# One decoder kernel on one core: feed-forward attention's preamble with one root for two norms, its convolution on TensorE, queries and keys projected transposed, and value copies moved between engines

## The chip, the core and the metric
One core of a Trainium2 chip runs the whole program. Its engines work side by side and are called as in the trace: PE (TensorE, matrix multiplication), DVE (VectorE), ACT (ScalarE), POOL (GpSimd) and SP, which issues transfers. The metric is the device time of one execution in microseconds (us), as a median of runs.

## What is computed
A decoder of four layers over 32 sequences of 64 tokens with 128 features, float32. Each layer adds three things to x: an attention, a cross-attention and a feed-forward part, each behind a layer norm. The change lies mostly in layer 1, whose feed-forward part is itself an attention followed by a mixture of experts, and its input is normed twice in a row:

```python
def _attn(x, ln_w, ln_b, conv_w, attn_w, proj_w, n_head):   # in _L1_ffn_ref, 16 heads
    h = _layernorm(x, ln_w, ln_b)
    hc = jnp.transpose(h, (0, 2, 1))
    hc = jnp.pad(hc, ((0, 0), (0, 0), (2, 0)))
    hc = jax.lax.conv_general_dilated(hc, conv_w, window_strides=(1,), padding='VALID', ..., feature_group_count=C)
    h = jnp.transpose(hc, (0, 2, 1))
    qkv = h @ attn_w
    q, k, v = jnp.split(qkv, 3, axis=-1)
    ...
    q = q * cos + _rotate_half(q) * sin
    k = k * cos + _rotate_half(k) * sin
    scores = jnp.einsum('bqhd,bkhd->bhqk', q, k) / jnp.sqrt(jnp.float32(D))
    scores = jnp.where(causal, scores, jnp.float32(-1e+30))
    p = jax.nn.softmax(scores, axis=-1)
    y = jnp.einsum('bhqk,bkhd->bqhd', p, v).reshape(B, T, C)
    return y @ proj_w
...
x = x + _attn(x, ln1_w, ln1_b, conv_w, attn_w, proj_w, n_head)
...
x = x + _L1_attn_ref(_layernorm(x, axis=-1), L1_attn_Wq, ..., L1_attn_gamma)
x = x + _L1_xattn_ref(_layernorm(x, axis=-1), ctx_1024, ...)
x = x + _L1_ffn_ref(_layernorm(x, axis=-1), L1_ffn_ln1_w, ...)
```

The convolution is causal with three taps, one filter per feature. Layer 1's own attention weighs its masked scores with powers of a decay in place of a softmax. Layer 3's attention has 16 heads of 64 with rotary tables and a bias on q, k and v; its output is `y @ W_out.T + b_out`.

## The kernel before
The tokens lie as 16 tiles of 128 tokens (two sequences each) on 128 partitions; x stays in SBUF as `x_all`. The program is a row of stages. Layer 0 takes the first 257 us of the span. Stage **d1** (layer 1's attention l1a, cross-attention l1x, feed-forward attention l1f, and the norm l1m in front of its experts) runs in two rounds, 257 to 447 and 447 to 632. The experts of layer 1 (m1) follow until 728, stage d2 (layer 2) until 870, its experts (m2) until 990, stage **d3** (layer 3's attention l3a and cross-attention l3x) in four rounds until 1412, and layer 3's experts to the end.

In d1 a round has four **streams** of 256 tokens (two tiles). Each engine's program of a stream is a generator; at each `yield` the next stream's turn comes (`take_turns`). So an engine does step 1 of streams 0, 1, 2, 3, then step 2 of the four, and so on; order within an engine is fixed, and an instruction that waits holds up all that stand behind it. `ROUND_STEPS` says how many steps a round has before the next may follow. Streams 0 and 1 have tiles of their own (`xn`, `xnT`, `t_a`, `t_b`, `mT`, `hpad`); streams 2 and 3 have them cut out of large buffers, which the trace shows as `region_a`, `region_b`, `region_c`. In d3 a round has two streams; a round's heads are worked in two halves of eight (`hh` 0 and 1), the second some steps behind the first.

PSUM is handed out as eight banks in turn: PE claims a bank (`D_.claim`), fills it (`D_.fill`), a reader takes it (`D_.take`) and gives it back (`D_.done`). `turn` transposes on PE. `full` is one matmul of 128 by 128 with 256 columns; each float32 matmul shows as two instructions in the trace (x4 is two matmuls).

A norm: DVE takes statistics (`norm_stats`, L1519 and L1523), POOL adds epsilon and raises to the power -0.5 (`root`, L2425 and L2427), DVE scales (`norm_scale`, L1529).

The l1f preamble, per stream:
- DVE scales x to `y_g` (kept for the residual), takes statistics of `y_g`, POOL takes the second root, DVE scales `y_g` to `xn`.
- PE turns `xn`; ACT copies it to `hpad` (two leading zeros per sequence) with weight and bias of the norm.
- DVE makes the convolution, three passes of 256 columns over `hpad` (L1989, L1991, L1993) into `xnT`, and signals READY.
- PE multiplies `xnT` by the joint weights of q and k (`f1qk`), tokens on partitions, into one bank.
- DVE turns them by the rotary tables: two multiplies by cosine over 256 columns, four quarter multiplies by sine, one add over 512 columns (L2001, L2002, L2003, L2008). It signals READY again. Then it copies the values (L1885).
- PE transposes the turned k and q. ACT copies k four times under head masks (`masked`, L1194) and q four times with the rows of a head group (`grouped`, L1203), and PE makes the scores of eight heads at a time from these (first and second head steps).
- The softmax: DVE adds the mask (L1925) and takes the maximum (L1928), POOL subtracts it (L2474), ACT takes the exponential (L1184), PE turns the result, and so on.

In l1a, ACT makes the four masked q and four grouped k with bias; DVE copies the values with bias (L1887), adds the output bias to x (L1913), and makes the product of scores with the decay table (L1958).

In d3, DVE works the rotary products (L2136, POOL adds them, L2516) and copies the values from PSUM with their bias (L2147) between its last rotary product and its first softmax step.

## Time and profile before

| | |
|---|---|
| median of 3 runs | 1539.92 us (1532.82 to 1543.68) |
| profiled execution | 1536.41 us, span 1534.6 us |
| PE busy | 1080.6 us (70%) |
| DVE busy | 930.6 us (61%) |
| ACT busy | 509.3 us (33%) |
| POOL busy | 436.4 us (28%) |
| chain that ended last | PE 48%, DVE 29%, DMA 6%, ACT 6%, POOL 5% |

The span in 40 slices, busy tenths (9 is 90% or more), and TensorE's granted clock in tenths of full speed:

```profile
PE   3826533894888949567476388499899898897661
DVE  5685877566756666412686211287797796886611
ACT  2233533471634607122221155213315125024020
POOL 2020012041412414200415500385251350431213
PEclk8556665996869969679676599799999999898576
```

A slice is 38 us. l1f's preamble lies in the tenth slice (345 to 384) and, for the second round, in the fifteenth; PE and its clock are low there. The rows further down are of three kinds. A row of the timeline has the start in us, the length in us, engine, line, operation, what is written and read, shapes, and how many instructions are taken together; in brackets stands the idle time before it and what ended it. A row by line and form has busy time and mean ns of one. A row of windows has a stretch and what each engine was busy in it.

### The profile page before, as it was taken

The page shows a single profiled execution, that of the slowest core. Times are in us where ns is not written, and L with a number is a line of the kernel's source. Part 1 is how long each engine was busy: PE and PEld are TensorE (multiplying, and loading weights), DVE is VectorE, ACT ScalarE, POOL GpSimd, SP SyncE. Part 2 cuts the span into 40 slices and gives each one's busy share as a digit, 9 for nine tenths or more (in the row PEclk, how much of TensorE's full clock was granted, in tenths as well). Part 3 has the DMA queues.
Part 4 walks back from the last instruction along what each step waited for, and adds up shares of the span by engine and source line. Part 5 has one row for each costly group of instructions (what it writes and reads, how often), then busy time and mean ns, then how long its engine had stood idle before and what let it go on. Part 6 is the DMA issues. An engine that isn't in the chain of part 4 may idle for free.

```text
span 1534.6 us, 26854 instructions
## 1 busy us (share of the span) xinstructions
PE 1080.6 (70%) x10287; PEld 881.2 (57%) x10287; DVE 930.6 (61%) x2482; ACT 509.3 (33%) x1117; POOL 436.4 (28%) x575
## 2 busy tenths in 40 slices
PE   3826533894888949567476388499899898897661
PEld 2615412763677636567365377477677676685451
DVE  5685877566756666412686211287797796886611
ACT  2233533471634607122221155213315125024020
POOL 2020012041412414200415500385251350431213
PEclk8556665996869969679676599799999999898576
DMA  9000100000000000066100288200000000002053
GB/s 312 22 15 1 33 3 8 2 16 0 2 1 12 19 1 2 29 242 205 37 7 21 103 258 275 87 19 21 8 1 8 1 2 9 1 21 91 14 147 87
DMA packets 66285, 82.20 MB, mean 54 GB/s; under 512 B 17704, under 2 KB 53232, under 8 KB 65904
## 3 DMA queue, kind: packets, MB, share of 16 engines
q1 hardware_dynamic: 62064, 72.09, 15.0%
q0 software_dynamic: 4096, 8.40, 1.9%
q8 instruction: 84, 1.38, 0.4%
q14 instruction: 41, 0.34, 0.1%
HBM read 65.13 MB, written 15.34 MB: 52 GB/s over the span
## 4 chain that ended last, share of the span: by engine, by line
PE 48%; DVE 29%; DMA 6%; ACT 6%; POOL 5%; issue 5%; SPq 1%; DVEq 0%; POOLq 0%; ACTq 0%
PE psum L562 39%; PE psum L566 9%; DMA region_a<-e_dram 4%; DVE stats L1519 2%; DVE region_b L2147 1%; POOL sorted_dram L2539 1%; DVE soft L1925 1%; DVE mx L1928 1%; DVE region_b L1519 1%; POOL sorted_dram L2597 1%; DVE mv L1523 1%; ACT mT L1194 1%; POOL region_a L2601 1%; ACT region_b L1194 1%; ACT t_b L1203 1%
## 5 line engine op out<-in xcount | busy, mean ns | idle before, releaser
L562 PE MATMUL psum<-xnT,wd 128*128 128x256 f32 x568 | 150.1, 418 | 6.0 <-DVE soft L1925 4.5
L562 PEld LDWEIGHTS psum<-xnT,wd 128*128 128x128 f32 x568 | 114.1, 209 | 27.5 <-DVE soft L1925 8.1
L2425 POOL TENSOR_TENSOR veps<-mv,eps 128x2 f32<-128x2 f32 (+1 forms) x60 | 12.2, 203 | 404.2 <-DVE mv L1523 404.0
L566 PE MATMUL psum<-consts,xn 128*128 128x128 f32 x88 | 25.8, 403 | 143.0 <-DVE xn L1529 142.4
L1184 ACT ACTIVATE soft<-soft 128x512 f32<-128x512 f32 (+1 forms) x110 | 67.0, 616 | 168.7 <-POOL soft L2474 144.5
L2474 POOL TENSOR_TENSOR soft<-soft,mx 128x512 f32<-128x512 f32 x64 | 66.7, 1043 | 147.6 <-DVE mx L1928 147.6
L562 PE MATMUL psum<-region_b,region_a 128*128 128x128 f32 (+1 forms) x696 | 94.1, 295 | 16.2 <-DMA region_a<-e_dram 15.1
L2516 POOL TENSOR_TENSOR region_b<-t_a,t_b 128x256 f32<-128x256 f32 x128 | 92.3, 728 | 39.4 <-DVE t_b L2136 32.9
L566 PEld LDWEIGHTS psum<-consts,xn 128*128 128x128 f32 x88 | 15.0, 170 | 153.5 <-issue 142.8
L1188 ACT ACTIVATE probsT<-psum 128x512 f32<-128x512 f32 (+1 forms) x134 | 71.5, 557 | 94.6 <-PE psum L566 89.3
L566 PE MATMUL psum<-consts,soft 128*128 128x128 f32 (+1 forms) x432 | 70.9, 293 | 44.6 <-DVE soft L1742 19.3
L562 PEld LDWEIGHTS psum<-region_b,region_a 128*128 128x128 f32 (+1 forms) x696 | 85.0, 205 | 24.4 <-DMA region_a<-e_dram 20.1
L566 PE MATMUL psum<-consts,region_a 128*128 128x128 f32 x240 | 52.0, 340 | 51.3 <-DVE region_a L1827 24.8
L566 PEld LDWEIGHTS psum<-consts,soft 128*128 128x128 f32 (+1 forms) x432 | 47.4, 144 | 63.3 <-issue 34.6
L2292 DVE COPY region_b<-psum 128x128 f32<-128x128 f32 x58 | 16.9, 292 | 106.3 <-PE psum L562 83.2
L1188 ACT ACTIVATE xnT<-psum 128x256 f32<-128x256 f32 (+2 forms) x41 | 16.9, 423 | 162.0 <-PE psum L566 161.5
L566 PEld LDWEIGHTS psum<-consts,region_a 128*128 128x128 f32 x240 | 31.9, 162 | 65.9 <-DVE region_a L1827 26.2
L2136 DVE SCALAR_TENSOR_TENSOR t_a<-psum,vecs,consts 128x256 f32<-128x256 f32 x128 | 61.4, 480 | 10.3 <-PE psum L562 6.7
L562 PE MATMUL psum<-wd,xnT 128*64 128x256 f32 (+5 forms) x464 | 60.4, 363 | 9.0 <-DVE xnT L1993 9.0
L566 PE MATMUL psum<-consts,region_b 128*128 128x128 f32 (+1 forms) x138 | 36.7, 346 | 41.3 <-DMA region_b<-sorted_dram 34.3
L2136 DVE SCALAR_TENSOR_TENSOR t_b<-psum,vecs,consts 128x256 f32<-128x256 f32 x128 | 61.1, 477 | 2.9 <-PE psum L562 2.9
L562 PE MATMUL psum<-mT,t_b 128*64 128x256 f32 (+1 forms) x576 | 61.7, 353 | 1.2 <-ACT region_b L1194 0.5
(435 smaller groups left out, 2739.1 us busy)
## 6 DMA issues: line engine op xcount, KB each, us to landing
region_a<-e_dram SPq DMA_DIRECT2D x39, 514.0 KB, 4.6
region_a<-e_dram SPq DMA_DIRECT2D x19, 768.0 KB, 5.0
wd<-wd_dram SPq DMA_DIRECT2D x1, 4454.0 KB, 24.1
region_b<-e_dram SPq DMA_DIRECT2D x1, 4096.0 KB, 13.4
y_sorted_dram<-region_b SPq DMA_DIRECT2D x58, 64.0 KB, 4.4
region_b<-sorted_dram SPq DMA_DIRECT2D x13, 256.0 KB, 3.2
sorted_dram<-hpad SPq DMA_DIRECT2D x1, 3072.0 KB, 13.1
region_c<-sorted_dram SPq DMA_DIRECT2D x12, 256.0 KB, 3.6
```

Source lines behind the costliest of these rows:

```text
L562: return nc.tensor.matmul(o, l, r, start=start, stop=stop)
L566: return nc.tensor.transpose(o, i, ident[0:n, 0:n])
L1184: own.did(nc.scalar.activation(o, i, f, **k), sig_)
L1188: B.done(own, g, key, nc.scalar.activation(o, view(b) if view else b, f, **k))
L1194: ins = nc.scalar.activation(W.mT[:, r, :], b[:, 0:N2], ACT.Identity, scale=C["headmask"][:, r:r + 1], **({"bias": bias[:, r:r + 1]} if bi ...
L1203: ins = nc.scalar.activation(W.grouped4[i], b[:, 0:N2], ACT.Identity, scale=scale[:, i:i + 1], **({"bias": bias[:, i:i + 1]} if bias is no ...
L1519: own.did(V.bn_stats(W.stats[:, j, :], src[:, j, :]))
L1523: own.did(V.bn_aggr(W.mv[:, j, :], W.stats[:, j, :]), norm_sig(ph, "var") if j == W.T - 1 else None)
L2136: D_.done(own, g, (t, "p", k, c, i), V.scalar_tensor_tensor(heads(buf[:, n % 3, :], B2), heads(b[:, 0:N2], B2), C[names[i]][:, 4 * hh + c: ...
L2292: R_.done(own, 0, (name, "y", k), V.tensor_copy(slot_y[k % RING], b[:, 0:P]))
L2474: own.did(G.tensor_tensor(p, p, bc(m.unsqueeze(3), [P, 2, 4, SEQ]), ALU.subtract), stage(d, "shift", s))
L2516: own.did(G.tensor_tensor(W.qk3[:, k, c, :], W.t_a[:, n % 3, :], W.t_b[:, n % 3, :], ALU.add), stage("d3", "ready", s))
```

## The change
**l1f, norms.** The variance of a normed row is var/(var + eps), so both roots follow from the first statistics: POOL's `norm_of_norm` makes var + eps and var(1 + eps) + eps squared, and raises both to the power -0.5 in one operation; DVE scales x twice, to `xn` and to `y_g`. The second statistics and the second root go.

**l1f, convolution.** Three diagonal matrices (`conv_diag`, made by DVE in the set-up) let PE make the convolution as three accumulating matmuls over shifted views of `hpad`; ACT copies the result to `xnT`.

**l1f, queries and keys.** PE projects them transposed (features on partitions), twice: with `f1qk` and with `f1qks`, whose columns stand in the order that the rotation needs. DVE multiplies each bank of 512 columns by cosine and sine tables (`cosR`, `sinR`) and adds. POOL makes the four grouped queries from SBUF (`group_queries`), ACT the four masked keys from SBUF. The waits for these on PE are counted anew (`GROUPED`).

**l1a.** The grouped keys go from ACT to DVE, as one operation over three copies and one over the fourth; the add of the output bias is folded into the copy of x to `xg`.

**d3.** ACT copies the values out of PSUM instead of DVE, without bias. Since the weights of a softmax sum to one, the bias goes through the output projection once: b_out + b_v W_out is made between the experts of layer 1 and stage d2.

The loads change with it: 504 columns less in `vecs`, 112 more in `consts`, 256 more in `wd`.

The blocks of the diff stand in this order: the weights, the counts of the waits, PE in l1f, ACT in l1f and in d3, DVE in l1a and in l1f (where the three passes of the convolution and the seven rope operations go), POOL in l1f.

```diff
-       ("f1qk", 256), ("f1v", 128), ("f1o", 128), ("router", 4),
+       ("f1qk", 256), ("f1qks", 256), ("f1v", 128), ("f1o", 128), ("router", 4),
...
-GROUPED = {"l1a": 0, "l1x": 1, "l1f": 2, "l3x": 0}
+GROUPED = {"l1a": (0, 0, 0), "l1x": (1, 2, 3), "l1f": (4, 5, 5, 5), "l3x": (0, 1, 2)}
...
-                READY = stage("d1", "ready", s)
-                pe.wait_ge(READY.sem, READY.at(g, 0))
-                b = D_.claim(pe, g, (t, "qk"), "dve")
-                for j in range(T2):
-                    ins = mm(b[:, 256 * j:256 * j + 256], tile(W.xnT, j), C["f1qk"])
-                D_.fill(g, (t, "qk"), ins)
-                yield
+                D_.wait_read(pe, g, (t, "xnT"))
+                b = D_.claim(pe, g, (t, "conv"), "act")
+                for k in range(3):
+                    ins = mm(b[:, 0:N2], conv_diag[:, k, :], W.hpad[:, :, k:k + SEQ], k == 0, k == 2)
+                D_.fill(g, (t, "conv"), ins)
+                yield
+                D_.wait_read(pe, g, (t, "conv"))
+                for name in ("f1qk", "f1qks"):
+                    b = D_.claim(pe, g, (t, name), "dve")
+                    for i in range(2):
+                        ins = mm(b[:, N2 * i:N2 * i + N2], C[name][:, P * i:P * i + P], W.xnT)
+                    D_.fill(g, (t, name), ins)
                 values(g, t, W, W.xnT, C["f1v"])
-                pe.wait_ge(READY.sem, READY.at(g, 1))
-                for i, name in ((1, "k"), (0, "q")):
-                    turn(D_, g, (t, name), lambda j: W.t_b[:, j, P * i:P * i + P], T=T2)
...
-                masked(D_, own, g, (t, "k"), None, W)
-                grouped(own, g, (t, "q"), C["rowgroup_q"], None, s, W)
+                READY = stage("d1", "ready", s)
+                act.wait_ge(READY.sem, READY.at(g, 0))
+                for r in range(4):
+                    own.did(nc.scalar.activation(W.mT[:, r, :], W.t_a[:, 1, :], ACT.Identity, scale=C["headmask"][:, r:r + 1]),
+                            READY if r == 3 else None)
...
+                    for i in range(T2):
+                        b = D_.take(act, g, (t, "v", i))
+                        for e in range(2):
+                            r = slice(64 * e, 64 * e + 64)
+                            ins = nc.scalar.activation(W.vbd3[r, 2 * i:2 * i + 2, :, e, :],
+                                                       b[r, :].rearrange("p (s q d) -> p s q d", s=2, q=4), ACT.Identity)
...
+            def grouped(own, g, key, scale, bias, s, W):
+
+                b = D_.take(dve, g, key)[:, 0:N2].unsqueeze(1)
+                for o, i, n in ((W.grouped3, 0, 3), (W.grouped4[3].unsqueeze(1), 3, 1)):
+                    part, rows = bc(b, [P, n, N2]), bc(scale[:, i:i + n].unsqueeze(2), [P, n, N2])
+                    ins = V.scalar_tensor_tensor(o, part, bias, rows, ALU.add, ALU.mult)
...
+                for dst, k, signal in ((W.xn, 1, XN), (W.y_g, 0, None)):
+                    for j in range(T2):
+                        own.did(V.tensor_scalar(dst[:, j, :], W.xg[:, j, :], W.mv[:, j, 0:1], W.rstd2[:, k, j:j + 1],
+                                                ALU.subtract, ALU.mult), signal)
...
+                for name, table, dst in (("f1qk", "cosR", W.t_a), ("f1qks", "sinR", W.t_b)):
+                    b = D_.take(dve, g, (t, name)).rearrange("p (i q t) -> p i q t", i=2, q=B2)
+                    D_.done(own, g, (t, name), V.tensor_tensor(dst[:, 0:2, :].rearrange("p i (q t) -> p i q t", q=B2), b,
+                                                               bc(C[table].unsqueeze(1).unsqueeze(1), [P, 2, B2, SEQ]), ALU.mult))
+                own.sync()
+                own.did(V.tensor_tensor(W.t_a[:, 0:2, :], W.t_a[:, 0:2, :], W.t_b[:, 0:2, :], ALU.add), stage("d1", "ready", s))
...
+                def group_queries():
+                    READY, RG = stage("d1", "ready", s), stage("d1", "rowgroup", s)
+                    pool.wait_ge(READY.sem, READY.at(g, 0))
+                    q, rows = W.t_a[:, 0, :], C["rowgroup_q"]
+                    own.did(G.tensor_scalar(W.grouped4[0], q, rows[:, 0:1], None, ALU.mult), RG)
+                    for i in range(1, 4):
+                        own.did(G.tensor_scalar(W.grouped4[i], q, rows[:, i:i + 1], None, ALU.mult), RG if i == 3 else None)
```

How the order on three engines moves at l1f's preamble in d1's first round (one row stands for so many matmuls or operations as its x says; in the trace a float32 matmul counts twice). Names are tiles; `wd` holds the weights, `consts` the tables, `region_...` the tiles of streams 2 and 3.

PE before, from the last output projection of l1x (`wd,oT`) over the turn of the normed rows (`consts,xn`) to the projection of q and k (`wd,xnT`, 256 columns), the values (64 columns) and the transposes of q and k (`consts,t_b`):

```order
L562 MATMUL psum<-wd,oT 128x128 x4
L562 MATMUL psum<-wd,region_c 128x128 x4
L566 MATMUL psum<-consts,xn 128x128 x4
L566 MATMUL psum<-consts,region_b 128x128 x4
L562 MATMUL psum<-wd,xnT 128x256 x4
L562 MATMUL psum<-wd,region_b 128x256 x4
L562 MATMUL psum<-wd,xnT 64x64 x8
L566 MATMUL psum<-consts,t_b 128x128 x4
```

PE now, from the same turn on:

```order
L572 MATMUL psum<-consts,xn 128x128 x4
L572 MATMUL psum<-consts,region_b 128x128 x4
L568 MATMUL psum<-hpad,region_c 128x256 x6
L568 MATMUL psum<-region_a,region_c 128x256 x6
L568 MATMUL psum<-xnT,wd 128x256 x4
L568 MATMUL psum<-wd,xnT 64x64 x8
```

Behind the turns stand the twelve matmuls of the convolution (three per stream, from `hpad` and the diagonals in `region_c`), then per stream four projections and the values; the transposes are gone.

DVE before, from the second norm's scaling to the rope of stream 0 (its add of two tiles, L2008, comes after three more such rows):

```order
L1529 TENSOR_SCALAR xn<-y_g,mv,rstd 128x128 x4
L1529 TENSOR_SCALAR region_b<-region_b 128x128 x4
L1989 TENSOR_SCALAR xnT<-hpad,vecs 128x256
L1991 SCALAR_TENSOR_TENSOR xnT<-hpad,vecs,xnT 128x256
L1993 SCALAR_TENSOR_TENSOR xnT<-hpad,vecs,xnT 128x256
L2001 TENSOR_TENSOR t_b<-psum,consts 128x256
L2002 TENSOR_TENSOR t_a<-psum,consts 128x32x4
L2003 TENSOR_TENSOR t_a<-psum,consts 128x32x4
```

DVE now, from the scaling of stream 1 by the two roots to the values of stream 0:

```order
L2030 TENSOR_SCALAR xn<-xg,mv,rstd_twice 128x128 x2
L2030 TENSOR_SCALAR y_g<-xg,mv,rstd_twice 128x128 x2
L2030 TENSOR_SCALAR region_b<-region_b 128x128 x8
L2036 TENSOR_TENSOR t_a<-psum,consts 128x2x256
L2036 TENSOR_TENSOR t_b<-psum,consts 128x2x256
L2039 TENSOR_TENSOR t_a<-t_a,t_b 128x2x256
L1921 COPY vbd<-psum 64x32x8 x2
```

The convolution's three passes between PE's two pieces are gone; each stream has three wide rotary operations, and the values follow at once.

POOL before, from the last subtraction of a maximum in l1x over the first roots of streams 0 and 1 to that of stream 2 (the second roots of the four follow them in the same way):

```order
L2474 TENSOR_TENSOR region_a<-region_a,region_b 128x512 x2
L2425 TENSOR_TENSOR veps<-mv,eps 128x2
L2427 TENSOR_TENSOR rstd<-veps,neghalf 128x2
L2425 TENSOR_TENSOR veps<-mv,eps 128x2
L2427 TENSOR_TENSOR rstd<-veps,neghalf 128x2
L2425 TENSOR_TENSOR region_b<-region_b,eps 128x2
```

POOL now, from the root of stream 3 to the grouped queries of stream 0:

```order
L2494 TENSOR_TENSOR region_b<-region_b,eps 128x2
L2495 TENSOR_SCALAR region_b<-region_b 128x2
L2497 TENSOR_TENSOR region_b<-region_b,neghalf 128x2x2
L2505 TENSOR_SCALAR t_b<-t_a,consts 128x256
L2507 TENSOR_SCALAR t_b<-t_a,consts 128x256 x2
L2507 TENSOR_SCALAR qT<-t_a,consts 128x256
```

One root of four columns stands for two of two; behind the roots come sixteen multiplies of 256 columns, ahead of l1f's first subtraction of a maximum.

## Rows read from the trace of the kernel before

**Rows 1.** Timeline of DVE, round 0 of d1, the end of l1x and the norms.
```profile
354.26 0.42 DVE L1907 TENSOR_TENSOR xg<-xg,psum 128x256 f32<-128x256 f32 x1 [2.98 <-PE psum L562]
...
359.01 0.57 DVE L1529 TENSOR_SCALAR y_g<-xg,mv,rstd 128x128 f32<-128x128 f32 x2
...
364.44 1.09 DVE L1529 TENSOR_SCALAR xn<-y_g,mv,rstd 128x128 f32<-128x128 f32 x4
```

**Rows 2.** Timeline of all engines, the first and the last stream's projection.
```profile
367.91 2.08 PE L562 MATMUL psum<-wd,xnT 128*128 128x256 f32 x4 [0.81 <-DVE xnT L1993]
...
371.61 0.69 DVE L2008 TENSOR_TENSOR t_b<-t_b,t_a 128x512 f32<-128x512 f32 x1
...
385.15 2.07 PE L562 MATMUL psum<-wd,region_b 128*128 128x256 f32 x4 [3.67 <-DVE region_b L1993]
```

**Rows 3.** Timeline of all engines, from ACT's masked keys to the second head step.
```profile
388.94 1.57 ACT L1194 ACTIVATE mT<-psum,consts 128x256 f32<-128x256 f32 x4 [21.23 <-PE psum L566]
...
389.45 1.85 DVE L1885 COPY vbd<-psum 64x256 f32<-64x256 f32 x4
...
402.21 0.68 DVE L1925 TENSOR_TENSOR soft<-psum,consts 128x512 f32<-128x512 f32 x1
...
403.53 0.68 DVE L1925 TENSOR_TENSOR soft<-psum,consts 128x512 f32<-128x512 f32 x1
```

**Rows 4.** Windows: us, busy PE, PEld, DVE, ACT, POOL, then PEclk, DMA share, GB/s.
```profile
390.00:395.00 5.00, 4.97 (x62) 3.45 (x60) 2.91 (x8) 5.00 (x15) 0.00 (x0) 0.85 0.01 2
```

**Rows 5.** Timeline of DVE and PE, second round of d3, first half of the heads.
```profile
1118.11 5.72 DVE L2147 TENSOR_TENSOR region_b<-psum,vecs 64x512 f32<-64x512 f32 x8 [0.51 <-PE psum L562]
...
1120.59 3.43 PE L562 MATMUL psum<-region_b 64*64 64x64 f32 x128
...
1127.25 0.70 PE L562 MATMUL psum<-xnT,wd 128*128 128x256 f32 x2 [0.45 <-DVE soft L1925]
...
1128.57 0.70 PE L562 MATMUL psum<-xnT,wd 128*128 128x256 f32 x2 [0.62 <-DVE soft L1925]
...
1129.68 1.09 PE L566 MATMUL psum<-consts,soft 128*128 128x128 f32 x8 [0.41 <-DVE t_a L2136]
...
1130.61 3.62 PE L562 MATMUL psum<-xnT,wd 128*128 128x256 f32 x16
```

**Rows 6.** Groups of POOL by line and form: count, busy us, mean ns, idle before.
```profile
L2516 POOL TENSOR_TENSOR region_b<-t_a,t_b 128x256 f32<-128x256 f32 x128 | 92.3, 728 | 39.4 <-DVE t_b L2136 32.9
...
L2455 POOL TENSOR_TENSOR mlw<-mlw,neghalf 128x16 f32<-128x16 f32 x4 | 13.1, 3272 | 93.1 <-DVE mlw L1782 93.1
L2427 POOL TENSOR_TENSOR rstd<-veps,neghalf 128x4 f32<-128x4 f32 x12 | 12.8, 1070 | 0.9
L2425 POOL TENSOR_TENSOR veps<-mv,eps 128x2 f32<-128x2 f32 x48 | 9.7, 202 | 333.8 <-DVE mv L1523 333.5
```

**Rows 7.** Timeline of POOL and DVE at the end of d1's first round.
```profile
436.75 0.69 POOL L2427 TENSOR_TENSOR rstd<-veps,neghalf 128x2 f32<-128x2 f32 x1
...
439.11 1.01 POOL L2427 TENSOR_TENSOR region_b<-region_b,neghalf 128x2 f32<-128x2 f32 x1
...
439.15 0.42 DVE L2020 TENSOR_TENSOR x_all<-xg,y_g 128x256 f32<-128x256 f32 x1
```

**Rows 8.** Timeline of PE and DVE in l1a, first and second round.
```profile
264.98 1.91 PE L562 MATMUL psum<-xnT,wd 128*128 128x256 f32 x4
...
281.55 0.69 DVE L1958 TENSOR_TENSOR region_a<-psum,consts 128x512 f32<-128x512 f32 x1 [3.84 <-PE psum L562]
...
460.97 0.15 DVE L2263 COPY region_c<-region_c 128x1 f32<-128x1 f32 x1
...
472.45 0.69 DVE L1958 TENSOR_TENSOR region_a<-psum,consts 128x512 f32<-128x512 f32 x1 [1.67 <-PE psum L562]
```

**Rows 9.** Timeline of DVE between layer 1's experts and d2.
```profile
730.71 0.42 DVE L2029 TENSOR_TENSOR xg<-x_all,region_c 128x256 f32<-128x256 f32 x1 [8.78 <-DMA region_c<-y_sorted_dram,mlw]
```

**Rows 10.** Timeline of DVE at the start.
```profile
11.41 0.87 DVE L1519 BATCH_NORM_STATS2 stats<-x_all 128x6 f32<-128x128 f32 x4 [1.80 <-DMA vecs<-vecs_dram]
```

More of the change, by code:

```diff
@@ L788, in wait_grouped @@
             def wait_grouped(g, key, s, i):
-                if i < 3:
-                    RG = stage(STAGE[key[0][0]], "rowgroup", s)
-                    pe.wait_ge(RG.sem, RG.at(g, 3 * GROUPED[key[0][0]] + i))
+                t, (name, operand) = key[0], (key[0][0], key[1])
+                if i < len(GROUPED[name]):
+                    RG = stage(STAGE[name], "rowgroup", s)
+                    pe.wait_ge(RG.sem, RG.at(g, GROUPED[name][i]))
                 else:
                     D_.wait_read(pe, g, key)
+                if i == 0 and name == "l1a":
+                    D_.wait_read(pe, g, (t, "q"))
+                if i == 0 and name == "l1f":
+                    MASKED = stage("d1", "ready", s)
+                    pe.wait_ge(MASKED.sem, MASKED.at(g, 1))
             def softmax_heads(g, t, s, W):
@@ L1652, in prepare_ffn_and_times @@
                 own.did(V.tensor_scalar(bm3[:, :], C["headmask"], C["b3xk"], None, ALU.mult))
-                own.did(V.tensor_scalar(bg1[:, :], C["rowgroup"], C["b1k"], None, ALU.mult))
                 own.did(V.tensor_scalar(bg3[:, :], C["rowgroup"], C["b3xq"], None, ALU.mult))
+                for k in range(3):
+                    own.did(V.tensor_scalar(conv_diag[:, k, :], C["ident"], C["conv"][:, k:k + 1], None, ALU.mult),
+                            sig("conv_ready", 3))
                 own.sync()
@@ L1977, in program_d1 @@
                 yield
-                norm_scale(own, g, W.xg, W.y_g, ph, 2, None, W)
-                own.sync()
-                norm_stats(own, g, W.y_g, ph, W)
-                yield
-                t = ("l1f", s)
-                norm_scale(own, g, W.y_g, W.xn, ph, 3, XN, W)
-                yield
-                D_.wait_read(dve, g, (t, "xnT"))
-                conv = C["conv"]
-                xs = heads(W.xnT, B2)
-                own.did(V.tensor_scalar(xs, W.hpad[:, :, 0:SEQ], conv[:, 0:1], None, ALU.mult))
@@ L2318, in _ @@
             experts(own, "m1", SLOT_TILES1)
+            wide = wide_bias.rearrange("p (c t) -> p c t", c=8)
+            own.did(V.tensor_copy(wide, bc(C["b3v"].unsqueeze(2), [P, 8, P])), sig("value_bias_wide", 1))
+            b = D_.take(dve, 0, "value_bias")
+            D_.done(own, 0, "value_bias", V.tensor_tensor(C["b3o"], C["b3o"], b[:, 0:P], ALU.add))
             four_streams(program_d2, "d2", "m2")
```

109 lines of the change are left out of this document (56 added, 53 removed), and 2 rows, old and new, of the table VECS.

## The prediction

> **What bounds the kernel now.** I went from the page's chain of waits to the timeline of the three places that the diff touches, then to groups by line and form for prices, and to windows for TensorE's clock. The profiled execution took 1536.4 us (span 1534.6); the median of the runs shown is 1539.9, so my sum stands 3.5 us below it. Everything is worked out against 1536.4. I call under 1% (15.4 us) no change, since a measurement of this kernel can hardly tell less from nothing.
>
> The place that matters is the preamble of l1f, once in each of d1's two rounds. Its four streams take turns, step by step, on every engine. In round 0 DVE adds the previous output and takes statistics from 354.26 to 359.01, 1.19 per stream, repeats scale and statistics for the second norm until 364.44, and after the four streams' second scalings (1.09 for two of them) reaches the convolution at 366.5 [rows 1]. From there one stream is a closed circle of DVE, PE, DVE: three DVE passes over hpad, two PE matmuls (2.08), six rope operations and an add (0.69). PE then idles 3.67 until the next stream's third pass. The four PE pieces start at 367.91 and 385.15 and 5.75 apart between, so nothing overlaps [rows 2]. Behind it ACT serves eight operations per stream, and DVE's first second-head step starts at 402.21, with the next at 403.53: 1.32 per step from there [rows 3]. 402.21 is my anchor: what lies behind it is the same work in both kernels.
>
> **l1f, step by step.** *One root.* POOL gets per stream an add, a tensor_scalar and a pow over four columns. The nearest rows are 0.20 for the add and 1.07 for a pow over 128x4; bounds for the pow are 0.69 (two columns) and 1.07, and I take 1.07 [rows 6, 7]. 1.47 and a hand-over of about 0.15 (estimate) make 1.6 per stream, slower than DVE's 1.19, so POOL sets the pace: 355.5 + 4 x 1.6 = 362. DVE's four scalings per stream (1.09 for four, [rows 1]) start at 359.0; the last xn is there at 363, 3.5 earlier than before.
>
> *Convolution on PE.* Each stream costs three matmuls of 256 columns. At the low clock two took 2.08 [rows 2], so three take 3.1; at the full clock eight took 3.62 [rows 5], so three take 1.4. Which one holds is the main unknown. In the kernel before PE starts working without gaps at 385.15, and its granted clock over 390 to 395 is 0.85; between the levels 0.5 (1.2 GHz) and 1 (2.4 GHz) it rose near 391.5 then, when PE had worked on without a long gap since 385.15 [rows 2, 4]. After the change PE goes on without one from its turns (the four end at about 363.6), so I let it rise as late after these, near 369.7 (estimate): two convolutions at 3.1, two at 1.4, end 372.5. All low gives 376.0, all full 369.2.
>
> *Projection and rope.* PE: four matmuls of 0.45 and the values of about 0.7 are 2.5 per stream. DVE: two multiplies from PSUM (0.68 each, as the 128x512 step in [rows 3]), the add 0.69 [rows 2], the values copies 0.9 (half of 1.85 for two streams, [rows 3]): 2.95. DVE is the slower, starts when the first bank fills at about 373.4, and ends at 385.2. ACT's masked keys cost 1.57 per stream [rows 3] and follow within that pace. DVE's four first-head steps end at 385.2 + 4 x 1.32 = 390.5, where before the second head began at 402.21. **Gain 11.7, say 11.5 per round, 23 in all.**
>
> *Grouped queries on POOL.* Four multiplies of 128x256, one input, stand per stream ahead of POOL's first subtraction of the maximum. No such row exists. From above the nearest is POOL's two-input operation of that size, 0.728 [rows 6]; from below, DVE's price for 256 columns, 0.42 [rows 1]; the far end is POOL's dearest arithmetic, the pow over 16 columns at 3.27 [rows 6]. Call the price p. DVE hands over a stream each 2.95, so p up to 0.74 is hidden behind DVE; beyond, the third and fourth streams' scores and every later subtraction wait, 16 x (p - 0.74) per round. I take 0.6: one input is less work than the two-input row. Cost nothing.
>
> POOL can also be slowed from outside. A pow over 128x2 that took 0.69 took 1.01 while DVE ran an add of two SBUF operands for 0.42 [rows 7]. The new DVE add is of that kind, 0.69 per stream, while POOL multiplies: by proportion 0.32 / 0.42 x 0.69 = 0.53 per stream. With p = 0.728 POOL then needs 3.44 against 2.95, 2 us per round more, 1508; with p below 0.6 nothing changes. The Trainium skill, "GPSIMD Engine Reference", section 1 (Specifications), says that POOL shares its SBUF interfaces with VectorE and contends with DVE instructions of two SBUF inputs, which this row agrees with. Its section 4.1 advises against elementwise work on this engine but holds one-input operations to be roughly at line rate; by that p would be near the DVE price and the time 1504.
>
> **l1a.** ACT gives up four grouped keys per stream, DVE takes them as one operation over 768 columns and one over 256, and loses one bias add. From 0.42 for 256 and 0.68 for 512 columns I get 0.95 and 0.42, with values 0.93: 2.3 per stream on DVE. PE's first key bank is full at 266.9 [rows 8]; 266.9 + 0.65 (the copy of x turned into an add, four streams, estimate; bounds 0 and 4 x 0.42) + 4 x 2.3 + four products of 0.69 = 279.5, against 281.55 + 0.69 before: 2.5 gained after rounding down. In round 1 DVE is busy choosing experts until 461.1: the same work ends at 473.7, against 472.45 + 0.69: 0.6 lost [rows 8]. **Gain 1.9.**
>
> **d3.** DVE's value copies with bias (eight, 5.72 for two streams) move to ACT, at some 0.6 each (estimate, from 1.57 for four of half the width, [rows 3, 5]). In a round's first half DVE runs them from 1118.11 to 1123.83, while PE's scores begin at 1120.59; so DVE's first softmax step is 2.3 late. PE cannot take all of it: it then waits 0.45, 0.62 and 0.41 for DVE's reads [rows 5], and runs nearly without gaps afterwards. I count 1.7 per round, and 1.5 in the first, where POOL also issues gathers. In the second half PE has no gap; nothing. **Gain 6.6** (bounds 0 and 4 x 2.3 + 4 x 2.3 = 18). If ACT's copies came late, PE's products with the values would be the next to wait, and they stand behind the whole softmax.
>
> **At nothing.** The fold of the value bias (one wide DVE copy, eight PE matmuls, one DVE add) lies where DVE waits 8.78 for a gather [rows 9]; without that cover it would cost about 4 us (estimate: copy and add by the DVE rows, eight matmuls of 128 columns). The three diagonal operations of the set-up: under 1 us on DVE. The load of vecs shrinks by a third; DVE waited 1.80 for it [rows 10]; I count 0.8 gained (0 to 1.8).
>
> **Sum:** 23 + 1.9 + 6.6 + 0.8 = 32.3; 1536.4 - 32.3 = **1504**.
>
> **Rivals.**
> 1. *POOL's multiplies are dearer or contended*: p = 1.1 costs 16 x 0.36 = 5.8 per round, 1516; from 1506 to 1527. For it: [rows 7], and nearly all of POOL's rows cost more per column than DVE's. Against: one input only. 0.17, of it 0.03 above 1524.5.
> 2. *The clock stays low through the preamble*: convolutions end at 376.0, projections cost 4.2 + 1.1 per stream and end at 397, first heads end near 404.4; 2 lost per round instead of 11.5 gained: 1531. Against: PE has no gap here, and it rose after 385.15 in a mix with short gaps. 0.08.
> 3. *d3 gives nothing back*, because PE's next banks bind: 1511. 0.09.
> 4. *The clock is full early*: 3.3 more per round, 1497. 0.05.
> 5. *Slower*: a tensor_scalar with a per-partition operand on POOL is priced like the pow. From p = 1.75 the whole gain is gone (32 x 1.01 = 32.3), from p = 2.34 it is slower by over 1% of the median; at 3.27 the time is 1504 + 32 x 2.53 = 1585. Against: no POOL operation but the pows is that dear per element. 0.05.
>
> **How the numbers follow.** My forecast has 0.56, alone 1499 to 1511. Faster by over 1% (below 1524.5): 0.56 + 0.14 + 0.09 + 0.05 = 0.84; within 1%: rival 2 and the top of rival 1, 0.11; slower: 0.05. The range 1492 to 1522 leaves out rivals 2 and 5, the top of rival 1 and a little below, together under 0.2.
>
> **What will show it.** Right: in l1f PE's convolutions follow its turns without a gap; the granted clock rises in them; DVE's rope runs back to back at 2.95 per stream; the first second-head step is 11 to 12 us earlier after the same l1x; POOL's multiply is at or under 0.73; in d3 DVE goes from its last rope to its softmax with PE's scores as releaser. Wrong: a DVE idle in front of softmax that POOL or ACT releases (rivals 1, 5), PEclk at 0.5 through the projections (rival 2), or PE's three waits in d3 still there (rival 3).

## The result, and the profile after

The changed kernel takes 1503.28 us (median of 4 runs, 1498.32 to 1503.63) against 1540.14 for the kernel before on the same chip: ratio 0.974, 95% interval 0.971 to 0.977, faster by 2.6%. Its profiled execution took 1503.38 us (span 1501.6), 33.0 less than the one before.

| | before | after |
|---|---|---|
| PE busy | 1080.6 us (70%) | 1086.7 us (72%) |
| DVE busy | 930.6 us (61%) | 877.4 us (58%) |
| ACT busy | 509.3 us (33%) | 527.1 us (35%) |
| POOL busy | 436.4 us (28%) | 463.5 us (31%) |
| chain that ended last | PE 48%, DVE 29%, POOL 5% | PE 51%, DVE 25%, POOL 9% |

To place the 33 us I cut both spans at the same instruction, DVE's add of an output projection to x for stream 0, with which l1a, l1x and l1f end in each round; the add with which l1x ends is the start of l1f. The windows, first the two of l1f before, then l1x and l1f of both rounds after (us, then busy PE, PEld, DVE, ACT, POOL with instruction counts, PEclk, DMA share, GB/s):

```profile
354.26:433.94 79.68, 55.26 (x578) 40.15 (x578) 52.34 (x141) 33.10 (x72) 23.80 (x32) 0.78 0.01 1
542.24:622.12 79.88, 55.40 (x578) 40.29 (x578) 52.33 (x140) 33.26 (x72) 23.82 (x32) 0.78 0.00 1
```

```profile
300.30:352.02 51.72, 47.47 (x562) 35.00 (x562) 33.37 (x76) 34.25 (x73) 20.23 (x24) 0.93 0.04 12
352.02:419.71 67.69, 57.44 (x602) 43.97 (x602) 43.39 (x96) 30.03 (x60) 36.61 (x44) 0.90 0.01 1
477.29:526.40 49.11, 44.53 (x562) 32.52 (x561) 33.36 (x77) 32.66 (x73) 22.29 (x26) 1.00 0.05 15
526.40:593.99 67.59, 58.12 (x602) 44.70 (x602) 43.45 (x97) 30.04 (x60) 36.74 (x44) 0.90 0.01 1
```

l1f lost 12.0 and 12.3 us. DVE is busy 9 us less in it, POOL 13 us more. The two l1x windows hold the same work and differ by 2.6 us: the granted clock is 0.93 in one, 1.00 in the other. A swing of that size is in both kernels (51.70 and 49.23 us before), and the edits leave l1x's operations as they are.

| piece | before | after | gain | forecast |
|---|---|---|---|---|
| l1a, round 0 (from the last write of x) | 45.05 | 41.66 | 3.4 | 2.5 |
| l1f, round 0 | 79.68 | 67.69 | 12.0 | 11.5 |
| l1a, round 1 (from the end of l1f) | 59.07 | 57.58 | 1.5 | -0.6 |
| l1f, round 1 | 79.88 | 67.59 | 12.3 | 11.5 |
| d3, scores of the first half to the add of that half's output, four rounds | 38.05 + 3 x 35.6 | 35.78 + 3 x 33.5 | 8.5 | 6.6 |
| all else | | | -4.7 | 0.8 |

Of the last line 1.1 us is in front of d1, 2.4 between l1f's end and d3's first scores, and 2.5 in d3 between the pieces; behind d3's last piece 1.3 is won. So d3 as a whole, from its first scores to the last of these adds, gained 6.0 us (353.4 before, 347.4 after) and not 8.5. Edits in these places are the set-up with its loads, the value bias, and the value copies of d3's second half; that half takes 14.44 us from the first half's add to its own in both kernels. The timeline of the preamble in round 0 (start, length, engine, line, operation, shapes, count, idle time and its end):

```profile
360.77 5.16 PE L568 MATMUL psum<-hpad,region_c 128*128 128x256 f32 x12
365.78 2.75 PE L568 MATMUL psum<-region_a,region_c 128*128 128x256 f32 x12
369.43 0.69 DVE L2036 TENSOR_TENSOR t_a<-psum,consts 128x512 f32<-128x512 f32 x1 [8.48 <-PE psum L568]
371.82 0.94 POOL L2505 TENSOR_SCALAR t_b<-t_a,consts 128x256 f32<-128x256 f32 x1 [12.04 <-DVE t_a L2039]
372.52 0.69 DVE L2036 TENSOR_TENSOR t_a<-psum,consts 128x512 f32<-128x512 f32 x1
376.35 1.95 POOL L2507 TENSOR_SCALAR t_b<-t_a,consts 128x256 f32<-128x256 f32 x2
383.81 1.82 POOL L2507 TENSOR_SCALAR region_c<-region_b,consts 128x256 f32<-128x256 f32 x2
383.93 1.08 PE L568 MATMUL psum<-region_b,region_c 128*64 128x256 f32 x8 [2.64 <-POOL region_c L2505]
386.43 0.68 DVE L1971 TENSOR_TENSOR soft<-psum,consts 128x512 f32<-128x512 f32 x1
386.50 2.05 POOL L2514 TENSOR_TENSOR soft<-soft,mx 128x512 f32<-128x512 f32 x2
```

The closed circle of [rows 2] is gone: PE makes the twelve matmuls of the four convolutions (24 instructions) and then the projections without a gap. The granted clock rises towards the end of the first piece: 12 instructions take 5.16 us, the next 12 take 2.75, and the clock is 0.50 from 361.02 to 364.02, 0.73 over the next 3 us and 1.00 behind. DVE's first second-head step is 34.4 us behind the start of l1f (386.43 - 352.02), where it was 47.95 [rows 1, 3]. But POOL is now busy without a gap from 371.82 to 386.50, PE waits 2.64 for it, and POOL's first subtraction comes 3.9 us after DVE's first maximum (381.88 + 0.69). So of the 13.5 us won at DVE 12.0 are left at the end of l1f.

### The profile page after: what moved, and what is told of

It reads as the page before. It is cut to its first block, busy times and chain, and to the rows that moved or that the text cites. A ratio compares the mean times of both kernels' runs of the same rounds, so it can differ in the third digit from the quotient of the medians.

```text
span 1501.6 us, 26868 instructions
## 1 busy us (share of the span) xinstructions
PE 1086.7 (72%) x10351; PEld 892.4 (59%) x10351; DVE 877.4 (58%) x2342; ACT 527.1 (35%) x1125; POOL 463.5 (31%) x599
## 4 chain that ended last, share of the span: by engine, by line
PE 51%; DVE 25%; POOL 9%; DMA 7%; issue 5%; ACT 3%; SPq 0%; DVEq 0%; POOLq 0%; ACTq 0%
PE psum L568 42%; PE psum L572 9%; DMA region_a<-e_dram 5%; DVE stats L1553 2%; POOL sorted_dram L2579 1%; POOL sorted_dram L2637 1%; POOL region_a L2641 1%; DVE mx L1974 1%; DVE region_b L1553 1%; DVE soft L1971 1%; POOL soft L2514 1%; DVE mv L1557 1%; DVE region_a L1563 1%; POOL region_a L2514 1%; DVE region_b L1872 1%
## 5 line engine op out<-in xcount | busy, mean ns | idle before, releaser
L568 PE MATMUL psum<-xnT,wd 128*128 128x256 f32 x600 | 156.5, 416 | 1.6 <-DVE t_a L2166 1.6
L568 PEld LDWEIGHTS psum<-xnT,wd 128*128 128x128 f32 x600 | 121.6, 210 | 21.1 <-DVE t_a L2166 2.0
L1437 ACT ACTIVATE region_b<-psum 64x512 f32<-64x512 f32 x64 | 37.9, 591 | 113.6 <-PE psum L568 112.3
L568 PE MATMUL psum<-region_a,region_c 128*128 128x128 f32 (+1 forms) x488 | 67.1, 281 | 0.4 <-ACT region_c L1487 0.4
L2594 POOL DMA_INDIRECT region_a<-y_sorted_dram,mlw x32 | 30.4, 951 | 108.3 <-DMA y_sorted_dram<-region_b 99.9
```

The lines of the kernel that those rows point to most:

```text
L568: return nc.tensor.matmul(o, l, r, start=start, stop=stop)
L1437: ins = nc.scalar.activation(W.vbd3[r, 2 * i:2 * i + 2, :, e, :], b[r, :].rearrange("p (s q d) -> p s q d", s=2, q=4), ACT.Identity)
L2594: G.indirect_dma_start(y[:, t, :], None, y_dram[0:P * tiles, :], row[t]).then_inc(gathered(t // TPG), 16)
```

## The experiments

All are compared with the kernel before on their own chip; since chips differ by some us, the pieces of the profile decide where a few us matter. The theory: l1f gained because the four streams overlap. The rivals: it gained because some operation got cheaper or moved (the convolution on PE, one root, the transposed projection); and POOL either holds the result back or is hidden.

### POOL's multiplies

```diff
-                    own.did(G.tensor_scalar(W.grouped4[0], q, rows[:, 0:1], None, ALU.mult), RG)
-                    for i in range(1, 4):
-                        own.did(G.tensor_scalar(W.grouped4[i], q, rows[:, i:i + 1], None, ALU.mult), RG if i == 3 else None)
+                    own.did(G.tensor_tensor(W.grouped3, bc(q.unsqueeze(1), [P, 3, N2]), bc(rows[:, 0:3].unsqueeze(2), [P, 3, N2]), ALU.mult), RG)
+                    own.did(G.tensor_tensor(W.grouped4[3], q, bc(rows[:, 3:4], [P, N2]), ALU.mult), RG)
```

> The changed kernel, but POOL makes the grouped queries of a stream in two wide tensor_tensor operations (768 columns for three groups, 256 for the fourth) in place of four tensor_scalars of 0.92 us. From POOL's rows for two inputs (0.728 for 256 columns, 1.043 for 512) the two should take about 1.4 and 0.7, 2.1 per stream in place of 3.7. Theory (POOL's price holds l1f back): POOL ends its multiplies about 4 us earlier per round, first transposes of the softmax about 2 us earlier, time 1499. Rival (POOL is hidden behind PE's steps of 1.6 us): within 1 us of the changed kernel, 1503.

In the second run POOL keeps groups 0 and 1, and ACT makes the other two behind its masked keys:

```diff
+                for i in range(2, 4):
+                    own.did(nc.scalar.activation(W.grouped4[i], W.t_a[:, 0, :], ACT.Identity, scale=C["rowgroup_q"][:, i:i + 1]),
+                            READY if i == 3 else None)
```

> The changed kernel, but ACT makes two of the four grouped queries of a stream, POOL the other two: POOL 1.84 us per stream in place of 3.7, ACT 1.7 plus 0.85 = 2.55, both under DVE's 2.95. Theory (POOL's price holds l1f back): as with the wide operations, 1499; the two should agree within 1 us, since both put POOL under DVE's pace. Rival (POOL is hidden): 1503.

Measured: 1496.73 us, ratio 0.969 (0.965 to 0.973), and 1498.16 us, 0.969 (0.966 to 0.973). l1f in both rounds, wide operations first, then ACT's share:

```profile
351.66:416.38 64.72, 56.07 (x602) 42.69 (x602) 43.02 (x96) 30.09 (x60) 30.52 (x36) 0.92 0.01 1
525.66:590.44 64.78, 56.15 (x602) 42.72 (x602) 43.05 (x96) 30.10 (x60) 30.52 (x36) 0.92 0.01 1
```

```profile
351.22:415.93 64.71, 56.02 (x602) 42.62 (x602) 43.04 (x97) 33.33 (x68) 29.76 (x36) 0.92 0.01 1
525.19:590.03 64.84, 56.06 (x602) 42.68 (x602) 43.12 (x97) 33.33 (x68) 29.89 (x36) 0.92 0.01 1
```

Two different ways to bring POOL under DVE's pace give the same 64.7 to 64.8 us, 2.8 to 3.0 less than the changed kernel per round. POOL held l1f back, and by that much. The groups of POOL by line and form, of the changed kernel and of the one with wide operations (count, busy us, mean ns):

```profile
L2505 POOL TENSOR_SCALAR t_b<-t_a,consts 128x256 f32<-128x256 f32 x4 | 3.7, 929 | 23.8 <-DVE t_a L2039 23.8
L2507 POOL TENSOR_SCALAR t_b<-t_a,consts 128x256 f32<-128x256 f32 x8 | 7.5, 951 | 0.0
```

```profile
L2505 POOL TENSOR_TENSOR t_b<-t_a,consts 128x768 f32<-128x768 f32 x4 | 5.9, 1469 | 25.7 <-DVE t_a L2039 25.7
L2506 POOL TENSOR_TENSOR qT<-t_a,consts 128x256 f32<-128x256 f32 x4 | 2.5, 612 | 0.0
```

The multiply with a per-partition operand costs 0.92 to 0.95 us; the same multiply with two tensor inputs, one of them broadcast, costs 0.61, and three of them in one operation 1.47.

### TensorE's clock in the preamble

```diff
+                    if j == 0:
+                        for _ in range(warm):
+                            mm(B.bank(g, key)[:, 0:N2], C["w1q"], C["f1qk"])
```

> The changed kernel with four more matmuls of 256 columns on PE, whose result is overwritten, ahead of the turns of l1f's preamble, where PE waits for DVE. Theory (the convolutions are late because of TensorE's low clock): the granted clock rises about 3 us earlier, the convolutions of all streams run at 1.4 in place of two at 2.6, the rope starts up to 2 us earlier per round, time 1499 to 1501. Rival (what binds there is the turns and ACT's copies to hpad, or POOL behind): no gain, 1503.

Measured: 1500.77 us, ratio 0.970 (0.967 to 0.974). Round 0 and round 1 of l1f:

```profile
350.38:415.07 64.69, 58.24 (x610) 44.41 (x610) 43.76 (x96) 29.79 (x60) 36.67 (x44) 0.95 0.01 1
524.34:592.09 67.75, 58.83 (x610) 45.06 (x610) 43.44 (x96) 30.03 (x60) 36.78 (x44) 0.93 0.01 1
```

Windows of 3 us inside them, the second and third of round 0, the third and fourth of round 1 (columns as above):

```profile
353.38:356.38 3.00, 2.26 (x9) 1.36 (x8) 2.76 (x15) 0.27 (x1) 2.66 (x7) 0.96 0.00 0
356.38:359.38 3.00, 1.71 (x8) 1.23 (x9) 2.90 (x12) 1.61 (x4) 1.59 (x4) 1.00 0.00 0
530.34:533.34 3.00, 1.72 (x7) 1.22 (x8) 2.92 (x12) 1.42 (x3) 1.74 (x4) 0.63 0.01 3
533.34:536.34 3.00, 3.00 (x9) 2.37 (x9) 0.06 (x1) 0.88 (x2) 0.00 (x0) 0.50 0.00 0
```

In round 0 the clock rose in time and l1f is 3.0 us shorter; in round 1 it was at 1.00 when the extra matmuls ran, fell to 0.50 over the gaps between the turns, and nothing was won. So the low clock does cost l1f some 3 us in round 0, and extra work ahead of the turns is no reliable way to get them back.

### The parts of l1f undone

Two roots again (DVE's four scalings, its second statistics, POOL's second root):

```diff
+                norm_scale(own, g, W.xg, W.y_g, ph, 2, None, W)
+                own.sync()
+                norm_stats(own, g, W.y_g, ph, W)
+                yield
+                norm_scale(own, g, W.y_g, W.xn, ph, 3, XN, W)
```

> The changed kernel with one part undone: the second norm of l1f has statistics and a root of its own again (DVE: four scalings and two more rows of statistics per stream, POOL: two roots of two columns). Theory: it lies on the path of l1f, DVE's last xn comes 3.5 us later per round, l1f takes 71.2 in place of 67.7, time 1510. Rival: POOL's backlog of multiplies and PE's clock behind it swallow part of it: l1f under 69.5, time 1503 to 1507.

Measured: 1508.43 us, ratio 0.977 (0.974 to 0.980); l1f 69.75 and 69.70 us, 2.1 more per round.

```profile
352.73:422.48 69.75, 56.05 (x602) 42.98 (x602) 46.40 (x112) 29.82 (x60) 38.11 (x48) 0.89 0.01 1
```

PE's convolutions start 12.6 us behind the start of l1f in place of 8.75, 3.9 later, but DVE's first rope starts 19.4 us behind it in place of 17.4, only 2.0 later: the convolutions took 5.8 us in place of 7.8 (360.77 to 368.53 in the changed kernel), since less of them lay at the low clock (the first twelve instructions took 3.25 us in place of 5.16).

The convolution on DVE again, in a step of its own for all four streams:

```diff
+                D_.wait_read(dve, g, (t, "xnT"))
...
+                own.did(V.tensor_scalar(xs, W.hpad[:, :, 0:SEQ], conv[:, 0:1], None, ALU.mult))
+                own.sync()
+                own.did(V.scalar_tensor_tensor(xs, W.hpad[:, :, 1:SEQ + 1], conv[:, 1:2], xs, ALU.mult, ALU.add))
+                own.sync()
+                own.did(V.scalar_tensor_tensor(xs, W.hpad[:, :, 2:SEQ + 2], conv[:, 2:3], xs, ALU.mult, ALU.add), stage("d1", "ready", s))
+                yield
                 for name, table, dst in (("f1qk", "cosR", W.t_a), ("f1qks", "sinR", W.t_b)):
```

> The changed kernel with one part undone: DVE makes the convolution in three passes again, but in a step of its own for all four streams ahead of the projections, so that the circle of DVE, PE, DVE stays broken. Theory (the gain is that the streams overlap, not that PE does the convolution): the four convolutions take DVE 5.5 us, end at about 366.5 on the scale of the changed kernel's first round, where PE's end at 368.4, and l1f is between 65 and 69 us against 67.7: 1498 to 1506. Rival (the gain is the convolution's move off DVE): l1f 5.5 us longer in each round, 1514.

Measured: 1501.60 us, ratio 0.973 (0.971 to 0.976). l1f and the timeline of its preamble:

```profile
351.44:416.19 64.75, 53.35 (x578) 38.69 (x578) 48.60 (x109) 28.58 (x56) 36.78 (x44) 0.87 0.01 1
```

```profile
360.26 0.34 DVE L2031 TENSOR_SCALAR xnT<-hpad,vecs 128x256 f32<-128x256 f32 x1
361.70 3.62 PE L568 MATMUL psum<-xnT,wd 128*128 128x256 f32 x8 [1.32 <-DVE xnT L2035]
365.07 0.49 DVE L2035 SCALAR_TENSOR_TENSOR region_b<-region_a,vecs,region_b 128x256 f32<-128x256 f32 x1
365.48 0.68 DVE L2039 TENSOR_TENSOR t_a<-psum,consts 128x512 f32<-128x512 f32 x1
```

The move of the convolution to PE is not the gain; it costs 2.9 and 2.8 us in the two rounds. DVE is free there anyway (it waits 8.48 us in the changed kernel), its passes take 5.3 us for the four streams, and stream 0's projection starts while DVE convolves the others. The rope starts 14.0 us behind the start of l1f in place of 17.4.

The old projection: tokens on partitions, DVE's seven rope operations, PE's transposes, and all eight copies on ACT:

```diff
+                for j in range(T2):
+                    ins = mm(b[:, 256 * j:256 * j + 256], tile(W.xnT, j), C["f1qk"])
...
+                for i, name in ((1, "k"), (0, "q")):
+                    turn(D_, g, (t, name), lambda j: W.t_b[:, j, P * i:P * i + P], T=T2)
...
+                masked(D_, own, g, (t, "k"), None, W)
+                grouped(own, g, (t, "q"), C["rowgroup_q"], None, s, W)
```

> The changed kernel with one part undone: queries and keys are projected with tokens on partitions again, turned by DVE's seven rope operations, transposed by PE, and both masked keys and grouped queries made by ACT, four each per stream; the convolution stays on PE, in a step of its own, and one root serves both norms. Theory (overlap is the gain): ACT's 2.9 us per stream sets the pace, l1f is within 2.5 us of the changed kernel's 67.7, time 1498 to 1508. Rival (the transposed projection is itself the gain): the rope's seven operations, the transposes and ACT's eight copies cost 5 us or more per round, time 1513 or more.

Measured: 1508.19 us, ratio 0.977 (0.975 to 0.980); l1f 68.20 and 68.04 us, 0.5 more per round.

```profile
350.78:418.98 68.20, 57.34 (x602) 43.21 (x602) 44.01 (x112) 35.40 (x76) 22.40 (x28) 0.87 0.00 1
```

The transposed projection as it stands is worth half a us. With POOL's wide operations, which take its backlog away, it is worth 3.5 (68.20 against 64.72): POOL's multiplies take back most of what it saves.

### The kernel before with one step split

```diff
                 own.did(V.scalar_tensor_tensor(xs, W.hpad[:, :, 2:SEQ + 2], conv[:, 2:3], xs, ALU.mult, ALU.add), stage("d1", "ready", s))
+                yield
                 b = D_.take(dve, g, (t, "qk"))
```

The only other edit is the count of d1's steps in `ROUND_STEPS`, from 36 to 37.

> The kernel before with one step split on DVE: in l1f the convolutions of the four streams stand ahead of the four ropes, in place of convolution, rope, convolution, rope. Nothing else changes: two roots, convolution on DVE, seven rope operations, transposes on PE, eight copies on ACT, values in d3 on DVE. Theory (the gain in l1f is that the streams overlap; the part-by-part undoings add up): l1f = 67.7 + 2.1 (two roots) - 2.9 (convolution on DVE) + 0.4 (old projection) = 67.3 us per round against 79.7, about 12 less in each of two rounds, ratio to the kernel before 0.984. Rival (the parts need each other: ACT's eight copies or the old rope hold the streams back when the convolution is on DVE as well): l1f over 73, ratio 0.991 or more.

Measured: 1520.12 us, ratio 0.985 (0.983 to 0.988), 22.55 us less than the kernel before on the same chip (1542.67), where the changed kernel takes 36.16 less (1506.51, below). l1f, and PE's and DVE's rows in it:

```profile
354.39:422.54 68.15, 52.87 (x578) 39.46 (x578) 51.68 (x140) 33.98 (x72) 23.79 (x32) 0.83 0.01 1
```

```profile
368.03 3.51 PE L562 MATMUL psum<-wd,xnT 128*128 128x256 f32 x8 [0.81 <-DVE xnT L1993]
371.37 1.89 PE L562 MATMUL psum<-wd,region_b 128*128 128x256 f32 x8
371.40 0.48 DVE L1993 SCALAR_TENSOR_TENSOR region_b<-region_a,vecs,region_b 128x256 f32<-128x256 f32 x1
371.80 0.42 DVE L2002 TENSOR_TENSOR t_b<-psum,consts 128x256 f32<-128x256 f32 x1
379.93 0.69 DVE L2009 TENSOR_TENSOR region_c<-region_c,region_b 128x512 f32<-128x512 f32 x1
```

This settles it for l1f. One `yield` on one engine takes 11.5 us from each round of l1f (68.15 and 68.32 us), against 12.0 and 12.3 for all edits together: DVE makes the four convolutions until 371.9, PE follows with the four projections in 5.2 us without its waits of 3.67, and DVE's four ropes run back to back from 371.80 to 380.62. On top of the split all other edits in l1f are worth 0.5 and 0.7 us together: what the one root (2.1) and the projection (0.5) win, the convolution's move (2.9) loses again. These three were each taken out of the changed kernel alone, so they need not add up exactly.

### The two other places

Grouped keys of l1a on ACT again, with bias:

```diff
                masked(D_, own, g, (t, "q"), bm1, W)
+                grouped(own, g, (t, "k"), C["rowgroup"], bg1, s, W)
```

> The changed kernel with one part undone: in l1a ACT makes the four grouped keys again. Theory: l1a returns to 45.1 and 59.1 us in the two rounds from 41.7 and 57.6, 4.9 in all, time 1508. Rival (the gain of 4.9 that the two profiles show there came from the folded output bias and the clock): at most 2 us slower, 1505.

Measured: 1513.24 us, ratio 0.980 (0.976 to 0.985). l1a takes 46.18 and 61.24 us, 4.5 and 3.7 more than in the changed kernel, so the rival is out: without the move nothing of l1a's gain is left. But it is also 1.1 and 2.2 more than in the kernel before, so the run puts no exact price on the move. And 2.7 of it came back at once: l1x of round 0, which the edit does not touch, ran at a granted clock of 1.00 in 49.03 us, where the changed kernel's ran at 0.93 in 51.72.

Values of d3 on DVE again, without bias:

```diff
+                            ins = V.tensor_copy(W.vbd3[r, 2 * i:2 * i + 2, :, e, :],
+                                                b[r, :].rearrange("p (s q d) -> p s q d", s=2, q=4))
```

> The changed kernel with one part undone: in d3 DVE copies the values out of PSUM again (without bias, which stays folded), as before. Theory (DVE's copies made PE wait 2.1 us in the first half of each of four rounds): 8 us slower, 1511, with PE's three waits for DVE of 0.45, 0.62 and 0.41 back in each round. Rival (d3 gave little, 6 us of the whole at most, because the clock takes some back): 1503 to 1507.

Measured: 1510.32 us, ratio 0.976 (0.972 to 0.980). The pieces from the first half's scores to the add of its output are 38.04 and three times 35.6 us, as before, in place of 35.78 and three times 33.5: 8.5 us. The second round of d3, the changed kernel (ACT, PE and DVE), then the one with values on DVE:

```profile
1092.13 4.91 ACT L1437 ACTIVATE region_b<-psum 64x512 f32<-64x512 f32 x8 [16.32 <-PE psum L568]
1094.60 3.43 PE L568 MATMUL psum<-region_b 64*64 64x64 f32 x128
1095.80 0.69 DVE L1971 TENSOR_TENSOR soft<-psum,consts 128x512 f32<-128x512 f32 x1 [4.18 <-PE psum L568]
1101.61 1.09 PE L572 MATMUL psum<-consts,soft 128*128 128x128 f32 x8
```

```profile
1094.87 3.43 PE L568 MATMUL psum<-region_b 64*64 64x64 f32 x128
1101.53 0.70 PE L568 MATMUL psum<-xnT,wd 128*128 128x256 f32 x2 [0.45 <-DVE soft L1958]
1102.85 0.70 PE L568 MATMUL psum<-xnT,wd 128*128 128x256 f32 x2 [0.62 <-DVE soft L1958]
1103.96 1.09 PE L572 MATMUL psum<-consts,soft 128*128 128x128 f32 x8 [0.41 <-DVE t_a L2153]
```

PE's three waits of [rows 5] are gone in the one and back in the other; from scores to the first transposes it is 7.0 us against 9.1. ACT's eight copies end at 1097.04, before its first exponential, which waits for POOL and starts at 1098.36.

### Better than both

The two edits that shortened l1f, together: convolutions on DVE in their own step, and POOL's wide operations. The second of these runs adds the extra matmuls, the third is the changed kernel once more.

> The changed kernel with both edits that made l1f shorter: DVE makes the four convolutions in a step of its own, and POOL groups the queries in two wide operations. Theory (each took 2.9 to 3.0 us from l1f by a wait of its own: the start of the rope, and POOL's backlog): together nearly 6, l1f 62, the first transposes of the softmax 3 to 4 us earlier than with either alone, and 6 us less than either alone in the whole: ratio to the kernel before 0.965. Rival (both shorten the same wait, POOL's end): l1f 64.7 as with either, ratio 0.969.

> As the run with the convolutions on DVE and the wide operations on POOL, with four more matmuls on PE ahead of l1f's turns whose result is overwritten. Theory (the low clock still costs PE 1.6 us in stream 0's projection): l1f up to 1.6 us shorter per round where the clock rises in time; rival (PE waits for DVE's convolutions between, the clock falls again or the gain is hidden behind DVE): the same within 1 us per round.

> The changed kernel once more, unchanged, beside the others of this call, so that they are compared on one chip: ratio 0.974 as first measured, l1f 67.7 and 67.6 us.

Measured: 1491.34 us, ratio 0.967 (0.965 to 0.970); 1492.37 us, 0.968 (0.965 to 0.970); the changed kernel 1506.51 us, 0.976 (0.973 to 0.979), with l1f at 67.74 and 67.60 us as before. l1f of the first, both rounds:

```profile
352.31:413.45 61.14, 51.31 (x578) 38.40 (x578) 47.84 (x108) 28.58 (x56) 30.55 (x36) 0.92 0.01 1
522.74:583.93 61.19, 51.20 (x578) 38.38 (x578) 47.89 (x108) 28.59 (x56) 30.61 (x36) 0.92 0.01 1
```

61.2 against 64.7 with either and 67.7 with neither: the two waits are independent, and they add up (2.9 and 3.0 alone, 6.5 per round together). The kernel is 15 us faster than the changed one on the same chip. The ratio of 0.965 that was expected is 0.967; the extra matmuls bring nothing beyond (l1f 61.14 and 61.28).

## Why the prediction was right

1504 was forecast and 1503.28 measured, and the three gains lie at the places that were named. That the two agree within 1 us is luck. The three places gave 37.7 us in the profiles where 31.5 were forecast, and 4.7 were lost elsewhere where 0.8 was to be won; inside l1f two errors cancelled as well. The sum also started from the profiled execution, 1536.4; by the medians on one chip the gain is 36.9 us and not 32.3.

- **The circle and its end**: right. The streams overlap, DVE's rope runs at 2.96 us per stream (2.95 forecast), and the run with one `yield` shows that this is nearly all of l1f's gain. The prediction took the overlap for a consequence of the new operations and did not ask what the order alone would do.
- **Convolutions at two clocks**: right in kind and a little too dear: 7.8 us for the four, 8.9 forecast; the first twelve instructions took 5.16 us and the last twelve 2.75. The clock rose about 13.5 us behind the start of l1f, where the forecast had 15.4 (369.7 - 354.26). The prediction did not ask the question that counts, whether DVE would have been faster: DVE's passes [rows 1, 2] were priced nowhere on the new schedule, and there they win 2.9 us per round over PE.
- **DVE's first second-head step**: 34.4 us behind the start of l1f; the forecast put it at 36.4 (47.95 less 11.5), 2 us too late. The forecast took what lies behind it for the same in both kernels; it takes 31.7 us before, 33.3 in the changed kernel, 30.5 with POOL's wide operations.
- **The price of POOL's multiplies**: wrong. The step that failed is "one input is less work than the two-input row": 0.6 was taken and 0.728 used as the near bound from above, and 0.92 to 0.95 measured. The rule that stood beside it was right: 16 x (0.92 - 0.74) = 2.9 us per round, and both runs that took POOL off the pace gave 2.8 to 3.0. So rival 1 came true in its mechanism. Without it l1f would have gained 15 us per round where 11.5 were forecast; with it 12.0 and 12.3 are left, near the forecast by this cancelling.
- **Contention on POOL**: there, and small. In three of the four streams a pair of multiplies takes 1.95 us when DVE's add of two SBUF operands runs beside it, and 1.82 where none does, 0.13 per stream where 0.53 was worked out by proportion; beside the second stream's add the pair keeps 1.82 (372.76), and the add takes 0.82 us in place of 0.69 (373.85). The Trainium skill, "GPSIMD Engine Reference", section 4.1, holds one-input operations to be roughly at line rate; here the multiply with a per-partition operand is more than twice DVE's price for 256 columns and dearer than POOL's own two-input form, so the measurement decides against it.
- **One root**: 2.1 us per round in place of 3.5. PE's convolutions start 3.9 us earlier by it, and 1.9 of these go again because more of the convolutions lies at the low clock.
- **l1a**: 4.9 us in place of 1.9. DVE's operations cost what was put down for them (1.02, 0.47 and 0.86 are 2.35 per stream, 2.3 forecast). In round 1 the sum stopped at the fourth product of scores with the decay table; the fifth and sixth (458.99) then found their banks full and ran without a wait, where before they waited 0.18 and 0.65 (473.32 and 474.66).
- **d3**: 8.5 us in place of 6.6. PE took all of the 2.1 us that DVE came earlier, not 1.7, and in the first round 2.3.
- **At nothing**: right for the value bias; DVE's wait for the gather behind it is still 5.60 us (703.89). The smaller load shortened DVE's wait from 1.80 to 1.25 us, but DVE's first statistics start only 0.25 us earlier (11.16 against 11.41), so the 0.8 that was counted is not there; d1 started 1.1 us later in this execution.

The line on l1a's round 1 and the one on the value bias, both of the changed kernel:

```profile
458.99 1.28 DVE L2004 TENSOR_TENSOR probsT<-psum,consts 128x512 f32<-128x512 f32 x2
```

```profile
703.89 0.45 DVE L2059 TENSOR_TENSOR xg<-x_all,region_c 128x256 f32<-128x256 f32 x1 [5.60 <-DMA region_c<-y_sorted_dram,mlw]
```

What stays open: the 4.7 us that the profiled execution lost elsewhere. 2.4 of them lie between l1f and d3's first scores (392.0 us before, 394.5 after). That stretch took between 390.9 and 396.4 us in the twelve profiles with the changed kernel's code in it, nine of them 393.8 or more, and 392.0 and 391.7 in the two with the code before. So it swings by more than was lost, but a cost of the change of some 2 us is not ruled out; no run was made on it. The stretches of d3 between the pieces swing too, between 68.4 and 70.4 us before and between 68.7 and 72.1 after.

## What to carry to other kernels

When several streams take turns on the engines and one step of an engine holds both ends of a round trip to another engine, look at the order first: here nothing overlapped, splitting the step was worth 11.5 us per round and cost one line, and all the cheaper or moved operations 0.5 to 0.7 on top of it. Before work is moved to an idle engine, price it on the engine that it leaves as well: that one may be idle at the same time and faster. Where an operation's form has no row, a row of another form is no bound for it.

## What was not expected of the hardware

A POOL multiply of 128x256 with a per-partition operand takes 0.92 us or more (changed kernel); the same with two tensor inputs, one broadcast, 0.61 us, and 128x768 in one operation 1.47 us (run with wide operations). The two-input add of d3 takes 0.728 us [rows 6]; why it is dearer than 0.61 is not shown.

The same l1x work takes 49.1 or 51.7 us, as the granted clock is 1.00 or 0.93 in it, and an edit upstream goes with it: both experiments on POOL won 3.0 us in l1f's first round and lost 2.6 in the next l1x. All six profiles whose first l1f took 64.8 us or less had 51.7 there, the four with 67.7 had 49.0 to 49.1. What the clock went by is not shown.
